# Slot fill moved into the attention, and a reordered start of the sparse feed-forward

### What does this kernel compute?

```python
x = x + tanh(g_xattn[0]) * L0_xattn(layernorm(x), ctx, ...)       # stage "mix"
x = x + tanh(g_ffn[0]) * L0_ffn(layernorm(x), ...)                # "route", "experts"
x = x + tanh(g_xattn[1]) * L1_xattn(layernorm(x), ctx, mask, ...) # "attend"
x = x + tanh(g_ffn[1]) * L1_ffn(layernorm(x), ...)                # "moe"

def L1_ffn(h, ...):                      # 4096 tokens, HIDDEN 256, INTER 128
    topk_idx, topk_weight = _gate(h)     # 4 of 16 experts per token, in 2 of 4 groups
    g, u = h @ gate_proj[e].T, h @ up_proj[e].T
    expert_out = (silu(g) * u) @ down_proj[e].T
    y = sum over the 4 chosen e of expert_out * topk_weight
    return y + (silu(h @ sg.T) * (h @ su.T)) @ sd.T    # the shared expert
```

### What does the change do?

The fill leaves `mix` and is written in the first four steps of `attend` from the router's own buffers. In `moe`, weights get five buffers in place of three (two in the answer buffer's space); the row loads for sends are issued after the first weight and input loads; the counts of part 0 are taken before the first split; odd weight sets are split by GpSimd, between its sends, and even ones by VectorE (before: the first twelve by VectorE, the last five by GpSimd after its sends); the norms of the last chunk move 3 pairs later and the later routing steps 2; its sends go out two per pair from the 16th routed pair; the 24 answer reads of part 0 are spread over 14 pairs instead of 18.

```diff
-def mix(nc, A, C, X2, XN, kept):
+def mix(nc, A, C, X2, XN):
...
-            kept.sync(sp, zero[:])
...
-            kept.gpsimd(pool)
...
+    def make_fill(self, pool):
+        nc = self.nc
+        nc.gpsimd.memset(self.xn[:, 0, :], 0.0)
+        nc.gpsimd.memset(self.s1[:], 0.0)
+        nc.gpsimd.memset(self.s2[:], 0.0).then_inc(self.fill_up, 1)
+        pool.wait_ge(self.fill_up, 1)
+        for q in range(SPLITS):
+            for kind in range(2):
+                last = nc.gpsimd.iota(self.fill_marks(q)[:, kind, :, 1].bitcast(I32), [[P, E1]], base=(PART_B[q] * TOP + E1 * kind) * P, channel_multiplier=1)
+        last.then_inc(self.fill_up, 1)
+
+    def store_fill(self, sp, q, kind):
+
+        sp.wait_ge(self.fill_up, 2)
...
+        sp.dma_start(rows_[:, :, 0:D], self.xn[:, 0, :].unsqueeze(1).to_broadcast([P, E1, D])).then_inc(self.filled, 16)
+        sp.dma_start(rows_[:, :, D:WIDE], self.fill_marks(q)[:, kind]).then_inc(self.filled, 16)
...
@@ attend, sync
+                for k in range(2 * SPLITS):
+                    if n == k * 4 // (2 * SPLITS):
+                        R.store_fill(sp, k // 2, k % 2)
@@ attend, gpsimd
             R.make_consts(pool)
+            R.make_fill(pool)
+            pool.wait_ge(R.filled, 64 * SPLITS)
             for i in range(4):
                 normed(0, i)
...
-EARLY = 12
+SENDS_FROM = 15
...
-    NX, NY, NR, NT, NS, NM = 6, 5, 3, 2, 4, 8
+    NX, NY, NR, NT, NS, NM = 6, 5, 5, 2, 4, 8
+    OWN = 3
...
-        raw = sb("raw", [P, NR, PER])
+        own = sb("raw", [P, OWN, PER])
+        spare = yb[:].rearrange("p a s n -> p (a s n)")[:, 2 * D:2 * D + (NR - OWN) * PER].rearrange("p (a n) -> p a n", a=NR - OWN)
+        raw = [own[:, k, :] for k in range(OWN)] + [spare[:, k, :] for k in range(NR - OWN)]
...
-        normed_at = {2 * i: i for i in range(4)}
-        turned_at = {1 + 2 * i: i for i in range(4)}
-        scored_at = {2 + 2 * i: i for i in range(4)}
-        exps_at, squash_at, groups_at, experts_at, weights_at, within_at, choice_at, placed_at = 10, 12, 14, 16, 18, 20, 22, 24
-        counted_at = {0: 0, placed_at + 1: 1}
-        tabled_at = {2: 0, placed_at + 3: 1}
-        sends_from = placed_at + 2
+        normed_at = {3 + 2 * i: i for i in range(4)}
+        turned_at = {4 + 2 * i: i for i in range(4)}
+        scored_at = {5 + 2 * i: i for i in range(4)}
+        exps_at, squash_at, groups_at, experts_at, weights_at, within_at, choice_at, placed_at = 12, 14, 16, 18, 20, 22, 24, 26
+        counted_at = {placed_at + 1: 1}
+        tabled_at = {0: 0, placed_at + 3: 1}
...
-            if k < EARLY:
-                eng.wait_ge(w_early, k + 1)
-            else:
-                eng.wait_ge(w_late, k - EARLY + 1)
+            eng.wait_ge(w_odd if k % 2 else w_even, k // 2 + 1)
...
-        for k in range(PART_B[0]):
-            asked_at.setdefault(answered_from + k * 3 // 4, []).append(k)
-            combined_at.setdefault(answered_from + k * 3 // 4 - 4, []).append(k)
+        for q in range(SPLITS - 1):
+            for i in range(PART_B[q]):
+                at = answered_from[q] + i * (STARTS_OF[q + 1] + TILES_OF[q + 1] - answered_from[q]) // PART_B[q]
+                asked_at.setdefault(at, []).append(PART_START[q] + i)
+                combined_at.setdefault(at - 4, []).append(PART_START[q] + i)
...
@@ moe, sync
             weights(0)
             load(0)
-            for h in range(NS):
-                load_row(h)
             weights(1)
             load(1)
             weights(2)
             for j in range(2, NX):
                 load(j)
+                if j + 1 < NR:
+                    weights(j + 1)
+            for h in range(NS):
+                load_row(h)
+            late_rows = {}
+            for h in range(FORMER, len(SENDS)):
+                late_rows.setdefault(ROUTED[SENDS_FROM + h - FORMER] + (4 if h < FORMER + NS else 8), []).append(h)
             for j in range(NX, PAIRS_ALL):
                 for n in range(2):
                     if 2 * (j - NX) + NR + n < EXPERTS:
                         weights(2 * (j - NX) + NR + n)
-                    if NS + 2 * (j - NX) + n < FORMER:
-                        load_row(NS + 2 * (j - NX) + n)
+                if j in (7, 8, 9, 10):
+                    load_row(NS + j - 7)
                 if j == STARTS_OF[0]:
                     ready(0)
-                i = j - sends_from - 5
-                if 0 <= i < 2 * (len(SENDS) - FORMER) and i % 2 == 0:
-                    load_row(FORMER + i // 2)
...
+                for h in late_rows.get(j, []):
+                    load_row(h)
...
@@ moe, gpsimd
             for h in range(FORMER):
+                low(2 * h + 1)
                 mark(h)
                 send(h, 0)
                 send(h, 1)
-            for k in range(EARLY, EXPERTS):
-                low(k)
             for r, j in enumerate(ROUTED):
                 scatter(j)
-                i = r + FIRST - sends_from
-                if i == 0:
+                h = FORMER + r - SENDS_FROM
+                if h == FORMER:
                     pool.wait_ge(R.idx_up, LAST + 1)
-                if 0 <= i < 2 * (len(SENDS) - FORMER):
-                    if i % 2 == 0:
-                        mark(FORMER + i // 2)
-                    send(FORMER + i // 2, i % 2)
+                if FORMER <= h < len(SENDS):
+                    mark(h)
+                    send(h, 0)
+                    send(h, 1)
...
@@ moe, vector
+            R.aggregate(dve, LAST, stat3)
+            counts(0)
+            R.inverse(dve, LAST)
+            dve.wait_ge(R.rs_up, LAST + 1)
             low(0)
             x_low(0)
             x_low(1)
-            R.aggregate(dve, LAST, stat3)
...
-                    if k < EARLY:
+                    if k < EXPERTS and k % 2 == 0:
                         low(k)
@@ moe, tensor
+            count(0)
             split(pe, 0)
             turn(0)
             turn(1)
```

More of the change, by code:

```diff
@@ L197, in mix @@
         psT = ps("psT", [P, 512])
-        kept.stage(m)
         w_in, wz_in, bdz_up, w_up, w2_made, w_split, gbt_up = (sem(n) for n in ("w_in", "wz_in", "bdz_up", "w_up", "w2_made", "w_split", "gbt_up"))
@@ L211, in mix @@
         zc_ready, z_ready = sem("zc_ready"), sem("z_ready")
-        C["spent"] = range(kept.spare_up.num, z_ready.num + 1)
+        C["spent"] = range(w_in.num, z_ready.num + 1)
         block = ctx.enter_context(nc.Block())
@@ L1066 @@
 PART_START, PART_B = (0, 24), (24, 8)
+SPLITS = len(PART_B)
 REGION = tuple((n + 1) * P for n in PART_B)
@@ L1085, in __init__ @@
         self.nc = nc
[L1086 to L1112, removed]
+        self.XS = [nc.dram_tensor(f"slots{q}", (512 * P, WIDE), F32, kind="Internal").ap() for q in range(SPLITS)]
+        self.answer_rows = [(PART_B[q] * TOP + 2 * E1) * P for q in range(SPLITS)]
+        self.YT = [nc.dram_tensor(f"answers{q}", (2 * self.answer_rows[q], D), F32, kind="Internal").ap() for q in range(SPLITS)]
 class Router:
@@ L1124, in __init__ @@
         self.below = m.sb("below", [P, NG, NG])
-        self.ebase = m.sb("ebase", [P, 2, E1])
+        self.ebase = m.sb("ebase", [P, SPLITS, E1])
         self.mv, self.sd, self.rs = m.sb("mv", [P, MOST, 2]), m.sb("sd", [P, MOST]), m.sb("rs", [P, MOST])
@@ L1131, in __init__ @@
         self.few, self.few2 = m.sb("few", [P, MOST]), m.sb("few2", [P, MOST])
-        self.before, self.running = m.sb("before", [P, E1 * MOST]), m.sb("running", [P, E1])
+        self.before, self.running = m.sb("before", [P, E1 * MOST]), m.sb("running", [P, SPLITS, E1])
         self.others = m.sb("others", [P, E1])
@@ L1138, in __init__ @@
         sems = ("made", "gw_in", "var", "sd_up", "rs_up", "ln_step", "ln_up", "xh_in", "xt_up", "es_up", "es_read", "summed",
-                "masks_up", "idx_up", "row_up", "step")
+                "masks_up", "idx_up", "row_up", "step", "fill_up", "filled")
         (self.made, self.gw_in, self.var, self.sd_up, self.rs_up, self.ln_step, self.ln_up, self.xh_in, self.xt_up, self.es_up, self.es_read, self.summed,
-         self.masks_up, self.idx_up, self.row_up, self.step) = (m.sem(n) for n in sems)
+         self.masks_up, self.idx_up, self.row_up, self.step, self.fill_up, self.filled) = (m.sem(n) for n in sems)
         self.row_in = [m.sem(f"row_in{r}") for r in range(2)]
@@ L1158, in make_consts @@
         nc, small = self.nc, dict(allow_small_or_imprecise_dtypes=True)
-        for q in range(2):
+        for q in range(SPLITS):
             nc.gpsimd.iota(self.ebase[:, q, :], [[REGION[q], E1]], base=P - 1, channel_multiplier=0, **small)
@@ L1168, in make_consts, with fill_marks @@
         pool.wait_ge(self.made, 2)
+    def fill_marks(self, q):
+        return (self.s1, self.s2)[q // 2][:, (q % 2) * 4 * E1:(q % 2 + 1) * 4 * E1].rearrange("p (k e a) -> p k e a", k=2, a=2)
+    def make_fill(self, pool):
[4 more added lines that the diff above has]
+        pool.wait_ge(self.fill_up, 1)
+        for q in range(SPLITS):
```

(123 more changed lines are left out.)

### What does the profiler show before the change?

One profiled execution on the slowest core, in us unless ns is written; L12 is line 12 of the kernel. 1 busy time (PEld: TensorE's weight loads), 2 busy tenths in 40 slices (PEclk: granted clock), 3 DMA queues, 4 the chain that ended last, 5 costly groups with the idle time before them and its releaser, 6 DMA issues. The chain is left out here.

```text
span 1544.0 us, 28059 instructions
## 1 busy us (share of the span) xinstructions
PE 1197.1 (78%) x9258; PEld 1091.8 (71%) x9258; DVE 946.0 (61%) x2119; ACT 783.6 (51%) x2201; POOL 509.7 (33%) x579
## 2 busy tenths in 40 slices
PE   3667316999489999999999999985788767678774
PEld 2455115889389988898888888874787666667673
DVE  4888684554276666668766777775876232233766
ACT  3555204553266667666667556653654343344442
POOL 4433233563100001000156005541434655554442
PEclk9776557999799999999999999997899878789987
DMA  2349854553400000000033103332844544444896
GB/s 89 121 132 244 218 110 135 145 150 82 138 8 8 8 8 15 21 15 8 29 124 111 29 1 121 125 106 95 280 132 140 171 135 150 131 126 156 268 273 231
DMA packets 139523, 177.11 MB, mean 115 GB/s; under 512 B 21985, under 2 KB 120449, under 8 KB 139393
## 3 DMA queue, kind: packets, MB, share of 16 engines
q1 hardware_dynamic: 110928, 122.62, 28.0%
q0 software_dynamic: 17792, 43.14, 8.7%
q10 hardware_dynamic: 10672, 9.65, 2.2%
HBM read 107.28 MB, written 68.09 MB: 114 GB/s over the span
## 5 line engine op out<-in xcount | busy, mean ns | idle before, releaser
L1617 ACT ACTIVATE attend_s<-attend_s,attend_less 128x128 f32<-128x128 f32 x512 | 198.3, 391 | 108.2 <-DVE attend_less L1758 104.6
L2268 POOL DMA_INDIRECT answers<-moe_yb,moe_dst x160 | 157.6, 985 | 194.0 <-DVE moe_dst L2406 81.7
L1572 POOL TENSOR_TENSOR router_xn<-rest_acc,router_mv 128x512 f32<-128x512 f32 x12 | 12.5, 1045 | 428.9 <-DVE router_rs L1234 375.6
L81 PE MATMUL moe_psU<-moe_wh,moe_xl 128*128 (+1 forms) x384 | 120.3, 313 | 2.1 <-issue 2.1
L2414 DVE TENSOR_TENSOR moe_it<-moe_it,moe_psU 128x256 f32<-128x256 f32 x96 | 40.2, 419 | 132.5 <-ACT moe_it L2329 68.6
L83 PE MATMUL moe_psU<-moe_wh,moe_xh 128*128 (+1 forms) x384 | 118.1, 308 | 1.0 <-issue 1.0
L82 PE MATMUL moe_psU<-moe_wl,moe_xh 128*128 (+1 forms) x384 | 118.5, 309 | 0.0
L2577 PE MATMUL moe_psI<-const_ident,moe_it 128*128 128x128 f32 x192 | 42.0, 303 | 95.0 <-DVE moe_il L2410 87.5
L1202 POOL DMA_INDIRECT slots<-router_row,router_idx x80 | 82.6, 1033 | 80.8 <-DMA router_row<-normed_rows 60.5
L1635 ACT ACTIVATE attend_pt<-attend_psS 128x1024 f32<-128x1024 f32 x64 | 65.5, 1023 | 84.2 <-PE attend_psS L1909 80.4
L1756 DVE SCALAR_TENSOR_TENSOR attend_s<-attend_psS,held_bias 128x1024 f32<-128x1024 f32 x64 | 78.0, 1219 | 45.4 <-PE attend_psS L1902 45.3
(11 more groups left out here) (386 smaller groups left out, 4216.5 us busy)
## 6 DMA issues: line engine op xcount, KB each, us to landing
moe_xg<-slots SPq DMA_DIRECT2D x160, 129.0 KB
moe_both<-answers SPq DMA_DIRECT2D x28, 512.0 KB
router_row<-normed_rows SPq DMA_DIRECT2D x40, 256.0 KB
slots<-mix_zero SPq DMA_DIRECT2D x4, 2048.0 KB, 21.1
layer_raw<-in_wi_dram SPq DMA_DIRECT2D x8, 1024.0 KB, 5.0
layer_raw<-in_wo_dram SPq DMA_DIRECT2D x8, 1024.0 KB, 6.9
moe_raw<-in_gex_dram SPq DMA_DIRECT2D x17, 384.0 KB
moe_both<-normed_rows SPq DMA_DIRECT2D x24, 256.0 KB
```

The costliest lines, as they stand in the source:

```text
L81: pe.matmul(out, wl, mh, start=first, stop=False)
L1617: last = nc.scalar.activation(s[:, g, j, :], s[:, g, j, :], ACT.Exp, bias=less[:, g, j:j + 1], accum_out=sm[:, g, j:j + 1])
L2268: nc.gpsimd.indirect_dma_start(out=R.YT[q], out_offset=bass.IndirectOffsetOnAxis(ap=dst[:, r % NM, s:s + 1], axis=0), in_=yb[:, r % NY, s, ...
```

### How fast was the old version?

| what | value |
| --- | --- |
| time, median of 3 | 1547.88 us (1547.42 to 1548.23) |
| profiled execution, its own time | 1546.6 us |
| its span | 1544.0 us |
| TensorE busy | 1197.1 us (78%) |
| VectorE busy | 946.0 us (61%) |
| ScalarE busy | 783.6 us (51%) |
| GpSimd busy | 509.7 us (33%) |
| data moved | 177.11 MB, mean 115 GB/s |

### What was predicted before the run?

At the sparse feed-forward's start, TensorE was taken as starved, DMA as nearly full, and ScalarE's 16.8 us weight wait as bounding the gain. 1547.9 - 3 (fill) - 10 (start) = about 1535 us, range 1523 to 1547.

### Faster or slower?

The edit cost 0.82% of the run time.

The changed kernel takes 1560.22 us (median of 7 runs, 1556.6 to 1563.31); the kernel before 1547.65 us (8 runs, 1544.23 to 1549.3). The ratio is 1.0082, interval [1.0067, 1.0096]: slower by about 12.6 us. The profiled execution took 1554.97 us, its span is 1553.3 us.

What follows compares the result with a forecast made beforehand.

Steps and rivals of the forecast that it cites:

- taking the slot fill out of the first stage: End of the first stage: without the fill's four transfers, 3 of the 10 us from 160 to 170 us come back.
- the new start of the sparse feed-forward: Sparse feed-forward start: earlier weight loads, five buffers, first table during the first load, later norms; counted as 10 us gained.
- the denser answer reads: Answer reads of the sparse feed-forward: packing them closer was counted as zero.
- the packed sends: Later sends, two per pair for sixteen pairs instead of one for thirty-two: same work, counted as zero.
- a wait for weights of 16.8 us: Sparse feed-forward start: ScalarE's wait for weight transfers before the weight copies; bounds the gain, 10 us counted.
- the way to a slower end: GpSimd's eight splits alternating with sixteen sends, some 31 us, delay the first routed pair; with packed sends, 1552 us; slower 0.12.
- The window from 160 to 170 us: First stage: VectorE works 0.25 us of 10, DMA engines 74% occupied; read as draining stores behind the fill.
- the fill is hidden in the attention: Attention: little transfer traffic and first normed rows wanted only after several steps, so the fill there was taken as hidden.

### Why was the prediction wrong?

The forecast was 1535 us, from 3 us for taking the slot fill out of the first stage, 10 us for the new start of the sparse feed-forward, and nothing for the denser answer reads and the packed sends. Measured were 1560.22 us against 1547.65.

**The step that failed most: the denser answer reads were counted zero, as the same work; they are the main cause of the slowdown.** With their old spacing put back in the changed kernel, 24 reads over 18 pairs in place of 14, the ratio to the kernel before fell from 1.0082 to 1.0012, 0.0070 or about 11 us. With the 14-pair spacing alone in the kernel before it rose to 1.0065, about 10 us. The mechanism is in the windows. The reads start at pair 74 in both kernels; here they are before, in the stretch of the reads and in the one to about pair 94 (length, busy time and count of TensorE, its weight loads, VectorE, ScalarE, GpSimd, then the granted clock, DMA share and GB/s):

```profile
1428.00:1511.00 83.00, 59.58 (x413) 55.44 (x414) 56.33 (x133) 38.37 (x105) 37.28 (x36) 0.89 0.88 275
1511.00:1520.00 9.00, 8.41 (x62) 7.92 (x62) 7.06 (x15) 5.20 (x13) 3.86 (x4) 0.88 0.41 147
```

and after:

```profile
1428.00:1511.00 83.00, 56.30 (x345) 52.98 (x345) 54.97 (x127) 32.26 (x88) 31.24 (x30) 0.82 0.86 269
1511.00:1527.00 16.00, 15.61 (x121) 15.35 (x120) 8.47 (x21) 9.91 (x26) 7.95 (x9) 0.89 0.29 99
```

The same 83 us move nearly the same bytes, 275 and 269 GB/s, at 0.88 and 0.86 DMA share, but TensorE does 413 matmuls in them before and 345 after. The first to the last sum of the 24 answers took 85.0 us before (from the trace) and 80.7 after: packing brings the reads' end forward by only 4 us. VectorE, which adds the answers, is in both kernels nearly always busy or waiting for them in these 83 us: busy 56.33 us before and 54.97 after, and its waits for answers are (in total, times, longest, in us), before and after:

```profile
DVE moe_both L2483 <- DMA moe_both<-answers: 22.9, 17, 2.7
...
DVE moe_both L2494 <- DMA moe_both<-answers: 26.2, 19, 3.2
```

In a run of the changed kernel whose 24 reads brought half of their bytes, the 83.7 us from pair 74 to pair 88 became 71.5, and the whole kernel 0.9992 of the kernel before. So the transfers hold part of the rate; in 55 of those 71 us VectorE was busy, with the additions and the pairs. The granted clock of the stretch was lower too, 0.82 against 0.89; TensorE sat idle in 26.7 of the 83 us, so the clock is not read as the cause here, though no run separates it. What packing does is to leave fewer pairs inside the stretch. They run afterwards, where TensorE is busy 15.61 of 16 us and the DMA share is 0.29: from pair 74 to 94 the pairs took 92.6 us before and 102.6 after. The prediction counted the work of the reads, which had not changed, and not the pairs that they overlapped with: with the reads over, the six pairs from 88 to 94 of the changed kernel took 18.9 / 6 = 3.15 us each, under the reads 83.7 / 14 = 6.0.

**The start: the wait was rightly named, the gain was lost to what the prediction had named as the way to a slower end.** The forecast counted 10 us of a wait for weights of 16.8 us. That wait fell to 11.4 us: the weights do come earlier, and at pair 4 (by the start of VectorE's product for it) the changed kernel was 1106.8 - 1094.9 = 11.9 us ahead, 2.0 of them from an earlier end of attention. At pair 12, the first that needs the sends, it was 0.5 us behind. In between GpSimd worked in series, eight times a split and two sends. Two of these rounds in its timeline (start, length, idle before):

```profile
1086.10 1.85 POOL L2273 TENSOR_TENSOR moe_wl<-moe_yb,moe_wh 128x768 fp32r<-128x768 f32 x1
1087.90 0.14 POOL L2290 IOTA moe_both<- 128x2 int32 x1
1087.97 0.85 POOL L2291 COPY moe_both<-router_weight 128x2 f32<-128x2 f32 x1
1089.10 1.01 POOL L2299 DMA_INDIRECT slots<-moe_both,router_idx  x1 [0.28 <-POOL moe_both L2291]
1090.41 0.98 POOL L2299 DMA_INDIRECT slots<-moe_both,router_idx  x1 [0.31 <-issue]
...
1116.40 1.84 POOL L2273 TENSOR_TENSOR moe_wl<-moe_raw,moe_wh 128x768 fp32r<-128x768 f32 x1
...
1119.38 1.01 POOL L2299 DMA_INDIRECT slots<-moe_both,router_idx  x1 [0.28 <-POOL moe_both L2291]
1120.70 0.98 POOL L2299 DMA_INDIRECT slots<-moe_both,router_idx  x1 [0.30 <-issue]
```

The last send leaves at 1120.7 us; before it left at 1100.4 us:

```profile
1100.44 0.98 POOL L2286 DMA_INDIRECT slots<-moe_both,router_idx  x1 [0.30 <-issue]
```

The chain of waits of the changed kernel goes from the last send, over SyncE's reads of the table of tiles (left out here), to the load of the first routed tiles and to TensorE (start, length):

```profile
1120.70 2.52 DMA slots<-moe_both,router_idx
...
1125.51 2.02 DMA moe_xg<-slots
1127.58 0.66 PE moe_psX L2557 x4
```

With all weight splits moved to VectorE, and nothing else altered, the changed kernel went from a ratio of 1.0082 to 1.0016, a gain of about 10 us, and pair 12 came 62.8 us after the end of attention in place of 71.1. With the old answer spacing as well it went to 0.9944, about 9 us faster than the kernel before. How much of these 9 us is the new start is not settled: up to pair 12 that execution gained 5.3 us on the kernel before (63.3 against 68.6), and its further gain, from pair 12 to 74, has no known cause. So 5 to 6 us of the 10 are seen, and only without the splits between the sends.

The prediction named this series, priced it at 31 us and gave a slower end a chance of 0.12. From the first split to the end of the last send it took 1121.7 - 1080.8 = 40.9 us: the price left out the marks that GpSimd makes for each send and the pauses between. Whether the series cost more than it ate is not shown: with the answer reads spaced as before, the kernel stood at 1.0012 [0.9993, 1.0032], an interval that holds both none and the 4 us that were forecast.

**The fill: 3 us forecast, none seen.** The window from 160 to 170 us was read as stores draining behind the fill. It is a serial chain of TensorE and ScalarE, and VectorE waits for its end. That end before, VectorE's copy of the last logits, from the timeline:

```profile
169.44 0.19 DVE L404 COPY layer_logits<-mix_psT 128x32 f32<-128x32 f32 x1 [9.38 <-PE mix_psT L518]
```

and after, with the DMA share of that window down from 0.74 to 0.31:

```profile
170.49 0.19 DVE L401 COPY layer_logits<-mix_psT 128x32 f32<-128x32 f32 x1 [9.39 <-PE mix_psT L515]
```

The same wait of 9.4 us, for TensorE, stands in both, and the stage ends no earlier. That the fill is hidden in the attention was right as far as the traces go: GpSimd's first norms, which now come behind the fill too, waited 200.9 us for VectorE, as before (201.6 us). The fill alone was not timed.

**The packed sends: zero forecast, no loss seen.** From pair 26 to pair 62, which hold all late sends in both kernels, it took 186.9 us before and 184.5 us after: slower while they go out (106.9 against 90.2 us to pair 44), faster behind them (77.6 against 96.7). No run undid them alone.

### What carries over to other kernels?

Where transfers, and the work on what they bring, set the length of a stretch, spread it over as many steps of other work as can run under it: here making it denser shortened it by 4 us of 85 and left four pairs to be done afterwards, while the DMA engines were mostly idle. When an engine that sends data for the next phase gets compute between its sends, follow that engine's own series to the moment when the next phase needs the last send, before counting a gain ahead of it. And before an idle engine beside busy transfers is put down to them, read what ends its wait: here it was another engine.

### What did the hardware show?

A VectorE split (two inputs in SBUF, the core's on-chip memory) was held up while GpSimd ran its own split. In the changed kernel's VectorE timeline:

```profile
1086.37 2.41 DVE L2404 TENSOR_TENSOR moe_wl<-moe_yb,moe_wh 128x768 fp32r<-128x768 f32 x1 [0.73 <-issue]
...
1090.62 0.95 DVE L2404 TENSOR_TENSOR moe_wl<-moe_raw,moe_wh 128x768 fp32r<-128x768 f32 x1
...
1116.16 2.91 DVE L2404 TENSOR_TENSOR moe_wl<-moe_raw,moe_wh 128x768 fp32r<-128x768 f32 x1
```

The first began inside GpSimd's split of 1086.10 to 1087.95 us and ended 0.83 us after it; the last began just ahead of the one of 1116.40 to 1118.24 us and ended 0.83 us after that; the one between met GpSimd's split of 1091.42 us only in its last 0.15 us and took 0.95 us. Five of the nine splits on VectorE were held up, by 11.03 - 5 x 0.95 = 6.3 us in all. With all splits on VectorE they took 940 to 998 ns. The low half of an input, which reads one operand from PSUM (TensorE's output memory) and one from SBUF, kept its length: the one at 1091.82 us, inside a GpSimd split, took 0.68 us, the others 0.68 to 0.69. How much of the 10 us that moving the splits gave back is this, and how much the series on GpSimd, was not separated by a run; the chain of waits goes over GpSimd.

One SBUF input is not always safe. In the kernel before, two norms of VectorE with a single tensor input, in SBUF, ran beside two GpSimd splits:

```profile
1116.73 3.66 POOL L2260 TENSOR_TENSOR moe_wl<-moe_raw,moe_wh 128x768 fp32r<-128x768 f32 x2 [0.41 <-ACT moe_wh L2317]
...
1117.27 3.27 DVE L2430 TENSOR_SCALAR router_xn<-rest_acc,router_mv,router_rs 128x256 f32<-128x256 f32 x2
```

They took 3.27 us; the same two in the changed kernel, beside no split, took 0.72 us.

The Trainium skill states, in SBUF — State Buffer, under "Who interferes with whom", that a VectorE instruction with two SBUF inputs contends with a GpSimd instruction that reads SBUF, and that one with at most one SBUF input does not, outside what the page calls VectorE's 2-port modes. The trace agrees on the first, with 2.03 to 2.91 us against 0.95 for four of the five splits and 1.56 us for the other; whether the two norms ran in such a mode, no run here shows.
